# The last group's sum amid the shared products, its adding ahead of the step's outputs, and the pair's first products ahead of the turn of the step's rows

**Profile.** The page is one execution under the profiler, slowest core; times in us unless marked ns, Lnnn a source line. Parts: engine busy times, 40 slices in busy tenths (PEclk is TensorE's granted clock), DMA queues, the critical chain, the costliest instruction groups (busy, mean ns, idle before and its releaser), DMA issues. The chain is left out here.

```text
span 2709.6 us, 52520 instructions
## 1 busy us (share of the span) xinstructions
PE 2359.4 (87%) x12336; PEld 2006.6 (74%) x12337; DVE 1067.6 (39%) x3518; ACT 873.9 (32%) x1897; POOL 1837.8 (68%) x1790
## 2 busy tenths in 40 slices
PE   0688867777889999999999999999999999884998
PEld 0455656666768888888888888888888888764997
DVE  8545443333333443343433434334333343423221
ACT  1233412222223333332333323333233333331443
POOL 2677767777777777777777777777777777720221
PEclk9899978889889999999999999999999999987999
DMA  8333433333346565564655646556565564523764
GB/s 278 85 103 101 114 100 114 106 113 110 110 145 178 141 183 173 151 183 139 181 172 149 181 139 183 167 156 182 141 182 165 157 183 141 178 70 105 226 189 116
DMA packets 256255, 405.92 MB, mean 150 GB/s; under 512 B 70073, under 2 KB 187001, under 8 KB 255578
## 3 DMA queue, kind: packets, MB, share of 16 engines
q0 software_dynamic: 95360, 232.54, 32.1%
q1 hardware_dynamic: 154218, 164.36, 18.8%
q10 hardware_dynamic: 6384, 6.42, 0.7%
HBM read 362.16 MB, written 41.01 MB: 149 GB/s over the span
## 5 line engine op out<-in xcount | busy, mean ns | idle before, releaser
L508 POOL DMA_INDIRECT region<-xn_d,idx_s x1568 | 1552.0, 990 | 541.6 <-issue 464.4
L1380 PE MATMUL p_agg<-region,onehot 128*128 128x258 f32 x3136 | 781.4, 406 | 128.5 <-DMA region<-xn_d,idx_s 102.7
L1380 PEld LDWEIGHTS p_agg<-region,onehot 128*128 128x128 f32 x3136 | 623.9, 203 | 253.5 <-issue 121.5
L1590 PE MATMUL p_h<-wkv_s,region 128*128 128x256 f32 x1248 | 319.7, 384 | 10.0 <-ACT wkv_s L657 5.4
L848 DVE TENSOR_TENSOR onehot<-row_s,iota_s 128x896 f32<-128x896 f32 (+1 forms) x225 | 246.1, 1094 | 190.1 <-issue 187.1
L1601 PE MATMUL p_y<-region 128*128 128x256 f32 x1248 | 314.5, 380 | 0.4 <-ACT region L664 0.4
L1566 PE MATMUL p_y<-w2s_s,work 128*128 128x256 f32 x784 | 245.2, 395 | 66.2 <-DVE wkv_s L1066 64.9
L664 ACT ACTIVATE region<-p_h,b_h 128x256 f32<-128x256 f32 x312 | 147.5, 473 | 473.0 <-PE p_h L1590 473.0
L671 ACT ACTIVATE work<-p_h,b1s_s 128x128 f32<-128x128 f32 x392 | 143.9, 367 | 433.5 <-PE p_h L1560 429.6
L1590 PEld LDWEIGHTS p_h<-wkv_s,region 128*128 128x128 f32 x1248 | 235.5, 191 | 43.6 <-issue 13.4
L1601 PEld LDWEIGHTS p_y<-region 128*128 128x128 f32 x1248 | 233.5, 190 | 36.9 <-ACT region L664 0.8
(11 more groups left out here) (255 smaller groups left out, 2811.3 us busy)
## 6 DMA issues: line engine op xcount, KB each, us to landing
region<-in_w1p SPq DMA_DIRECT2D x55, 1024.0 KB
region<-in_w2p SPq DMA_DIRECT2D x55, 1024.0 KB
region<-xn_d,idx_s POOLq DMA_INDIRECT x1568
rows_s<-slot_d SPq DMA_DIRECT2D x39, 258.0 KB, 3.6
region<-in_x SPq DMA_DIRECT2D x7, 896.0 KB, 5.2
xn_d<-region ACTq DMA_DIRECT2D x7, 896.0 KB, 7.2
rows<-in_x SPq DMA_DIRECT2D x49, 128.0 KB
xnr_s<-xn_d SPq DMA_DIRECT2D x49, 128.0 KB, 3.0
```

The source lines that it names most:

```text
L508: pool.indirect_dma_start(out=ring[b][:, u, 0:D], out_offset=None, in_=xn_d, in_offset=IND(ap=idx_s[b][:, u:u + 1], axis=0)).then_inc(s_ro ...
L1380: m = mm(p_agg[b % 2], onehot[:, b % 2, u, :], ring[b][:, u, :], start=u == 0, stop=u == U - 1)
L1590: m = mm(p_h[j % 2][:, 0:2, :].rearrange("p a b -> p (a b)"), w1p_s[0][:, c, j * P:(j + 1) * P], xgt_s[:, c, :], start=c == 0, stop=c == K ...
```

**Old kernel.**

| what | value |
|---|---|
| median of three runs | 2711.78 us |
| span of the profiled execution | 2709.6 us |
| PE (TensorE matmul) busy | 2359.4 us, 87% |
| POOL (GpSimd) busy | 1837.8 us, 68% |
| DVE (VectorE) busy | 1067.6 us, 39% |
| ACT (ScalarE) busy | 873.9 us, 32% |
| gathers (L508) | 1568, 990 ns mean |
| onehot builds (L848) | 225, 1094 ns mean |
| scatters of pair rows (L539) | 78, 1628 ns mean |

**Task.**

```python
xn = layernorm(x)
# gnn: mean over incoming edges, then three products
msg_sum = segment_sum(xn[src], dst)
mean = msg_sum / maximum(cnt, 1)
gnn = relu(relu(mean @ W_l.T + b_l + xn @ W_r.T) @ W_ln.T + xn)
# mix: linear attention over all nodes, then gelu(ret @ w1 + b1) @ w2 + b2 + xn
x = x + gnn + mix(xn)
# ffn: a shared expert (F = 1024) and the top 2 of 8 private experts
xf = layernorm(x)
shared = gelu(xf @ W1s + b1s) @ W2s + b2s
mask = top-2 gates of softmax(xf @ Wr), made to sum to 1
x = x + shared + sum_e mask[e] * (gelu(xf @ W1p[e] + b1p[e]) @ W2p[e] + b2p[e])
```

**Change tried.** On TensorE the sum of group 3 moves from the end of the step to behind the gnn product, and to steps that have a node tile. On VectorE the node's outputs are worked out after group 3's sum has been added. In a step with a pair that is not the closing one, TensorE turns the pair's rows and does the pair's first two up products before it turns the step's own rows and does the logits; ScalarE copies the turned rows of the step after the pair's first gelu.

```diff
-            def pair(between=None):
+            def pair(at, between):
...
-                    if between is not None and j == KF // 2:
+                    if j == at:
                         between()
...
+                def copy_xf():
+                    act.wait_ge(S["txf"], p)
+                    act.wait_ge(S["y"], p)
+                    nc.scalar.activation(xft_s[:, :, :], p_t[:, 0:2, :], ACT.Copy).then_inc(S["xfc"], 1)
+
...
                 if second:
-                    act.wait_ge(S["txf"], p)
-                    act.wait_ge(S["y"], p)
-                    nc.scalar.activation(xft_s[:, :, :], p_t[:, 0:2, :], ACT.Copy).then_inc(S["xfc"], 1)
                     if not first:
+                        copy_xf()
                         keep_xf()
                     if not isinstance(p, int):
                         with act.If_lt(unpaired, p_r):
-                            pair()
+                            pair(1, copy_xf)
+                        with act.Else():
+                            copy_xf()
                     elif p >= FIRST:
-                        pair(exps)
+                        pair(KF // 2, exps)
...
                 prepare(edges, 4, later=True)
-                node(finish_node)
                 prepare_rest(edges, 4)
                 finish(edges, 3)
                 prepare_next(at_group(edges[0], RING + 1))
+                node(finish_node)
                 follows(pay)
...
                 def first_half():
+                    if not first:
+                        transpose_xf(p)
                     pair_rows(p)
-                    logits(p)
+                    if not first:
+                        logits(p)
                     pair_up(0)
                     pair_up(1)
+                    if first:
+                        transpose_xf(p)
+                        logits(p)
                     if not first:
                         count()
...
                 sum_group(0)
                 if second:
-                    transpose_xf(p)
                     if not isinstance(p, int):
                         with pe.If_lt(unpaired, p_r):
                             first_half()
                         with pe.Else():
+                            transpose_xf(p)
                             logits(p)
                     elif p >= FIRST:
                         first_half()
                     else:
+                        transpose_xf(p)
                         logits(p)
...
                     if j == 3 and first:
                         gnn(p)
+                        sum_group(3)
                     if j == 4 and first:
                         mix(p)
-                sum_group(3)
```

**Predicted.** The prediction took GpSimd, which issues the gathers, as the bound from about 500 to 2380 us. It added about 3 us for moved onehot builds to 2711.8 us, giving about 2714 us, between 2698 and 2728.

**After the run.** Run time went up by 0.68%.

The change made the kernel slower: 2730.65 us median against 2711.97 us for the kernel before in the same runs, a ratio of 1.0068 with a 95% interval of 1.0057 to 1.0079. That is 18.7 us more. The profiled executions have spans of 2734.4 us and 2709.6 us, 24.8 us apart; that of the kernel after took 2736.15 us in all, above its median.

A forecast was written before the change was run, and what follows sets the result against it.

The forecast's parts named there:

- GpSimd was the bound of this stretch: From about 500 us to the last gather near 2380 us, GpSimd, which issues the gathers, sets the pace and waits for nobody.
- The work behind the last gather: One late step and the closing step, which keeps its order and its 2.98 us wait: at most +1 us.
- one added gap of about 0.8 us in the pair's start: On TensorE, where copies of the turned rows now alternate: about 0.8 us, fitting into the 1.7 us of idle time.
- some 1.7 us of slack: TensorE's idle time ahead of the first shared-down product, until VectorE has scaled the pair's output, in each of nine steps.
- only changes place: TensorE's group sum, half of 6.36 us, is moved by the reordering; what that saves on TensorE is worth nothing.
- builds of the onehot matrix that stretch gathers: Moved VectorE builds lengthen or spare GpSimd's gathers: between +18 and -20 us over about 37 steps.
- 0.1 us over 37 steps: Average cost of the moved builds over positions, +0.1 us a step, taken as about +3 us.
- 0.66 us in each of 37 steps: Present cost of the build at 1434.47; both builds missing gathers' starts was forecast as 0.5 us less a step, 2693 us.

**Why the prediction was wrong.**

**The cause.** The kernel became 18.7 us slower because TensorE's new idle time outgrew the slack that it had behind GpSimd. Before, GpSimd's gathers set the pace, and TensorE waited 45.5 us for the pair's output in the 1400 us from 900 to 2300 us. The change put in 42.1 us ahead of group 0's sum and 40.9 us in the pair's start, 83.0 us in all, and nothing was left of that wait. TensorE then set the pace: its steps had varied with the gathers, 42.31 us on the average, and now 28 of 32 lasted 43.04 us. GpSimd's gathers, which had started 6.5 us or more behind the sum that frees them to start, came up to 0.82 us behind it and were held there. The sum's move alone (with VectorE's part of it) took 2706.9 us and left 10.5 us of the slack. The pair's order alone took 2712.7 us and left 13.1 us. Each used up some 32 to 35 us of the 45.5 us at no cost in time; together they need 67.4 us, 21.9 us more than there was in these 33 steps, and the kernel was 18.7 us slower. Neither part is the culprit; the sum of both is. With both on TensorE, but VectorE working out the outputs before it adds group 3's sum as in the kernel before, the time was 2729.3 us and TensorE's steps again 43.04 us.

**Where the 1.28 us come from.** In the kernel before, TensorE came to the loop's end, its branches and its register work with a group sum of 3.1 us still to run, and the next sum followed without a gap. With the sum moved away, the last thing ahead of the loop's end is a product that must wait 0.42 us for ScalarE's last gelu. The reading offered here is that nothing behind that product is prepared until then, so that the register work of the turn stands bare. With the sum put just ahead of that product and all else of the change kept but VectorE's order, the gap and the 0.42 us wait were gone and the kernel took 2713.5 us against 2729.3 us. Both went together, so the runs don't tell whether the missing wait or the long sum ahead closed the gap. The Trainium skill, "Perfetto Trace Analysis", section "Sequencer Loop", says that engine instructions are pushed into a queue while control instructions are executed by the sequencer itself, in microcode. The traces agree with the part that can be seen, the 1.28 us gap and its going; that it is the sequencer's time is read from the order of instructions and was not measured by itself.

**What was predicted right.** Before the change GpSimd was the bound of this stretch: two separate parts that each put some 41 to 43 us of waits into TensorE's 1400 us moved neither the count of gathers (925 and 926 against 927) nor the time beyond 0.2%. The work behind the last gather was foreseen at most 1 us longer; it came out 2.5 us longer between the profiled executions, a small miss beside the rest.

**The step that failed.** The prediction took TensorE's cost as one added gap of about 0.8 us in the pair's start and held it against some 1.7 us of slack. Two terms were off. The slack read in one window of 400 us (15.2 us in 9 steps) was larger than it is over 1400 us, 45.5 us in 33 steps or 1.4 us. And the turn of the loop, 1.28 us a step, was left out altogether: with it the two come to 2.1 us, more than even 1.7 us. The pair's start itself was sized nearly right: its waits are 40.9 us, 1.25 us a step, and in the step that starts near 1429 us in the kernel before the weight loads had waited 0.28 and 0.21 us at the same place, so some 0.8 us is new. So GpSimd was taken to stay the bound after the change, and it didn't. A sum that "only changes place" was taken to be free, though it was also the cover for what followed it.

**The step that was beside the point.** The size of the range came from builds of the onehot matrix that stretch gathers, between 20 us gained and 18 us lost. The stretching is real, but the shift of the builds isn't the cause of the loss: with the builds moved and the pair's order as before, a gather lasted 978 ns, against 977 ns before, and putting VectorE's order back under the full change left 2729.3 us. Gathers did last longer where both parts stood, 986 ns, but there TensorE's period was 43.04 us in nearly every step, whatever the gathers did. The sum was also a little loose: 0.1 us over 37 steps is 3.7 us, 2711.8 + 3 is 2714.8 us, and by its own terms the gain could be 0.66 us in each of 37 steps, 24 us instead of 20. None of this decides the outcome. That the middle of the forecast lay on the slower side was luck. The range's upper end of 2728 us lay near the measured time for a reason that had no part in it.

**What to carry to other kernels.**

When one engine sets the pace and another waits for it a little in every step, that wait is a budget: write down its size (here 1.4 us a step) and charge every part of a change against it, because parts that are each free can together cost their excess. Before moving a long run of products away from the end of a loop, look at what stands behind it: here the branches and register work of the turn cost nothing with a sum of 3.1 us ahead of them and 1.28 us without it, so try to have the last thing ahead of a loop's turn long and waiting for nobody. If a wait of the kernel before is absent after the change, and the kernel is slower, the engine that used to wait is the first suspect. Lay the steps of both engines side by side: the one whose period doesn't follow the other's sets the pace. Here TensorE's was 43.04 us step after step while GpSimd's varied.

**What the runs showed of the hardware.**

- A turn of the loop on TensorE cost 1.28 us when the product ahead of it had waited 0.42 us for ScalarE, and nothing when a sum of 3.1 us stood ahead of that product and it waited for nobody.
- Gathers that started 0.06 to 0.8 us into a 1.09 us onehot build on VectorE lasted longer, 1.1 to 1.9 us: wherever in that part of the build they started, they ended 0.81 to 0.86 us behind its end. In the kernel before, one at 1434.76 us, 0.29 us after a build's start, took 1.61 us against 0.95 us; one that started 0.04 us after a build's start took 0.95 us. In the kernel after it is so again:

```profile
1770.42 1.09 DVE L853 TENSOR_TENSOR onehot<-row_s,iota_s 128x896 f32<-128x896 f32 x1 [2.33 <-issue]
```

```profile
1769.34 0.95 POOL L508 DMA_INDIRECT region<-xn_d,idx_s  x1 [0.30 <-issue]
1770.59 1.75 POOL L508 DMA_INDIRECT region<-xn_d,idx_s  x1 [0.30 <-issue]
```

  The gather that starts 0.17 us into the build takes 0.8 us more and ends 0.83 us after it. The Trainium skill, "SBUF — State Buffer", section "Who interferes with whom", says that a VectorE instruction with two inputs in SBUF contends with a GpSimd instruction that reads SBUF. The build has two such inputs, and the traces agree in that these gathers end at the same distance from the build's end, as if held until it; which of their accesses is held they don't show. Over a step of the kernel before it comes to under 1 us on the average (977 ns a gather against 950 ns), and the mean was 964 to 992 ns in the other kernels.
